# Relative-position attention on one core: the first pass of the first chunk is interleaved with its corrections, part of the second chunk's first pass moves into the first steps, and GpSimd clears two column ranges

## The chip, the cores and the metric

The kernel runs on one core of one Trainium2 chip. The metric is device microseconds of one execution; the kernel before took 2859.11 us as the median of three executions.

The core's engines have queues of their own and meet at semaphores. TensorE (PE in the profile, its weight loads PEld) multiplies into PSUM; VectorE (DVE), ScalarE (ACT) and GpSimd (POOL) do the rest; SyncE (SP) issues the transfers. Each engine works its instructions off in program order: whatever stands behind a waiting instruction waits too.

## The reference

Two batches of 2048 tokens with 256 channels pass through one post-norm layer:

```python
idx   = jnp.clip(pos[None, :] - pos[:, None], -MAX_REL, MAX_REL) + MAX_REL     # MAX_REL = 20
attn1 = jnp.einsum('bhqd,bhkd->bhqk', q, k)                                    # 16 heads of 16
attn2 = jnp.einsum('bhqd,qkd->bhqk', q, rel_k[idx])
attn  = jax.nn.softmax((attn1 + attn2) / scale, axis=-1)
w1    = jnp.einsum('bhqk,bhkd->bhqd', attn, v)
w2    = jnp.einsum('bhqk,qkd->bhqd', attn, rel_v[idx])
x     = layernorm(x + (w1 + w2) @ Wo.T + bo)
x     = layernorm(x + affine_layernorm(x + experts(x)))      # 2 of 8 experts for a batch
```

The score of a query and a key has a term of their distance, which differs from a constant only within 20 places of the diagonal. The kernel treats the constants as extra rows of the matrix product and the 41 diagonals as a *correction* in a narrow band.

## The kernel before, in words

Three parts follow each other: the projections (`project`), the attention (`attention`), the output projection with the experts (`experts`). The change touches the attention alone.

**Groups, chunks, steps.** Four heads make a group; there are 8 groups (4 per batch). A group's 2048 queries are cut into 4 chunks of 512, so there are 32 chunks. A chunk takes 16 steps, one for each tile of 128 keys, in an order that the table `ORDER` gives. In a step TensorE makes the scores of four heads (L765, 128 keys by 512 queries each), VectorE adds the correction where the tile lies near the diagonal (L988), ScalarE takes the exponential (L867), and TensorE multiplies the weights of the step before with the values (L784).

**The first pass.** The exponential needs each query's largest score, which a first pass finds ahead of time. It consists of *jobs* of kind "m": 64 for a chunk (4 heads, 4 query tiles of 128, 4 key ranges of 512). Such a job is a product of 512 columns on TensorE (L697); where the key range touches the band (`near_keys`), the job is *banded* and TensorE adds the correction with five or six small matmuls, or one (L705); then VectorE reduces the result to a maximum (L948). Of the 64 jobs of a group's first chunk 44 are plain and 20 are banded: 16 with five or six matmuls and four with one. In each query tile's four jobs the banded ones come last.

**The corrections.** A job of kind "d" (a *unit*) makes an eighth of the correction table `bt` for half a group: 16 small matmuls (L678), and then copies out of PSUM by ScalarE (L853, L854; units 0, 1, 3, 5) or by VectorE (L941, L944; units 2, 4, 6, 7). A job "r" turns the chunk's 64 row maxima (L713), VectorE copies them (L954), and three DMAs (L643) write them into rows of the query operand; the chunk's first scores wait for those rows.

**Banks and order.** All jobs share three PSUM banks in rotation: a job's product waits until the job three places before it has been taken out of its bank. `schedule()` writes the order of all jobs. Ahead of step 0 stand the 8 units of the first half-group, the first pass of chunk 0, its "r", and 16 jobs of chunk 1's first pass. Each step then carries four further jobs: before their products TensorE makes a head's scores (score, product, score, product, ...), then the corrections, then the values of the step before, then whatever other jobs the step has. So chunk n+1's first pass ends at step 11 of chunk n, where "r" follows, and step 12 begins the first pass of chunk n+2. The units of the next half-group stand at the ends of steps 4 to 11 of a group's first chunk (for its own second half) and of its third chunk (for the next group's first half). The last of them, unit 7 on VectorE, is thus the last job of step 11.

**The wait that the change touches.** In `maxima`, the first job of the first pass of a group's first or third chunk waits on TensorE until every unit of that half-group has been taken, whether that job needs the table or not:

```python
if job == first_pass(n)[0] and c in (0, 2):
    ...
    pe.wait_ge(s_atk, corrected_by_act(g, c // 2))
    pe.wait_ge(s_dtk, corrected_by_dve(g, c // 2))
```

In the program this is the first product of step 12, in the 15 places where the units stand in steps 4 to 11 (8 first chunks, 7 third chunks), and the first product of all.

**Clearing.** Two column ranges of `bt`, 64 by 32 elements a partition each, are never written by the units and are cleared: VectorE does it at the attention's start (L991, L992), and the first copies wait for `s_zero`.

Of the kernel before, what the change touches and what calls it, by code (L numbers as in the profile page):

```python
# [16 lines left out]
HG = 4  # L17
# [7 lines left out]
QC = S // CH  # L25
# [11 lines left out]
EDGE = 32  # L37
# [409 lines left out]
NCH = B * NG * QC  # L447
# [9 lines left out]
UNITS = P // KSTEP  # L457
BY_ACT = (0, 1, 3, 5)
TURNS = QT // TPC
LEAD = 4  # L460
# [101 lines left out]
def schedule():  # L562

    before = [("d", 0, 0, k) for k in range(UNITS)] + first_pass(0) + [("r", 0)] + first_pass(1)[:QC * LEAD]
    flow = [job for n in range(1, NCH) for job in first_pass(n)][QC * LEAD:]
    steps = [[] for _ in range(STEPS)]
    for t in range(STEPS):
        n, i = divmod(t, QT)  # L570
        g, c = divmod(n, QC)
        mine = steps[t]
        mine += flow[QC * t:QC * (t + 1)]
        if c == 0 and g and 1 <= i <= TURNS:
            mine.append(("w", g - 1, i - 1))
        if n + 1 < NCH and i == QT - LEAD - 1:
            mine.append(("r", n + 1))
        if c == 0 and g and i in (5, 7, 9, 11):
            mine.append(("t", g - 1, (i - 5) // 2))
        if c == 0 and QT - LEAD - UNITS <= i < QT - LEAD:  # L580
            mine.append(("d", g, 1, i - (QT - LEAD - UNITS)))
        if c == 2 and g + 1 < B * NG and QT - LEAD - UNITS <= i < QT - LEAD:
            mine.append(("d", g + 1, 0, i - (QT - LEAD - UNITS)))
    last = B * NG - 1
    after = [("w", last, k) for k in range(TURNS)] + [("t", last, k) for k in range(TURNS)]
    return before, steps, after


def attention(nc, t):
# [5 lines left out]
    with ExitStack() as ctx:  # L595
# [3 lines left out]
        bt = sb("bt", [P, QC, HG, TPC, WIN], F32)  # L599
# [67 lines left out]
        def _(pe):  # L667
# [14 lines left out]
            def maxima(job, j):  # L682
                _, n, h, i, kc = job
                g, c = divmod(n, QC)
                buf = g % 2
                q0 = P * (TPC * c + i)
                if job == first_pass(n)[0] and c in (0, 2):
                    if c == 0:
                        pe.wait_ge(s_k[buf], K_LOADS * (g // 2 + 1))
                        pe.wait_ge(s_init, 1)  # L690
                    pe.wait_ge(s_atk, corrected_by_act(g, c // 2))
                    pe.wait_ge(s_dtk, corrected_by_dve(g, c // 2))
                lo, hi = CH * kc, CH * (kc + 1)
                fresh = True
                for a, e, rows in ((lo, min(hi, q0), K_LEFT), (max(lo, q0), hi, K_RIGHT)):
                    if e > a:
                        mm = pe.matmul(sc[:, j % JOB_BANKS, a - lo:e - lo], qs[0:rows, buf, c, h, P * i:P * i + P],  # L697
                                       ks[0:rows, buf, h, a:e], start=fresh, stop=True, skip_group_check=True)
                        fresh = False
                return mm  # L700
# [97 lines left out]
            def in_turn(j, number):  # L798


                while number:
                    if JOBS[j][0] == "m":
                        quad_of_jobs(j, lambda h: None)
                        j, number = j + QC, number - QC
                    else:
                        job_on_pe(j).then_inc(s_job, 1)
                        j, number = j + 1, number - 1

            def quad_of_jobs(j, product):


                ends = []
                for h in range(HG):
                    product(h)
                    mm = job_on_pe(j + h)
                    if banded(j + h):
                        ends.append((j + h, mm))
                    else:
                        mm.then_inc(s_job, 1)
                for one, mm in ends:  # L820
                    close(one, mm)
# [19 lines left out]
        def _(act):  # L841
            def corrections(j):
                _, g, batch, k = JOBS[j]
                act.wait_ge(s_job, j + 1)
                if k == 0 and batch == 0:
                    act.wait_ge(s_zero, 1)
                    if g:
                        act.wait_ge(s_add, adds_before[QT * (QC * (g - 1) + 2)])
                if k == 0 and batch == 1 and g:
# [43 lines left out]
        def _(pool):  # L893
# [2 lines left out]
            pool.wait_ge(s_lower, 1)  # L896
            pool.affine_select(out=lower[:, :], in_=lower[:, :], compare_op=ALU.is_ge, fill=0.0, base=0,
                               pattern=[[1, MR]], channel_multiplier=-1).then_inc(s_lower, 1)
            pool.memset(bands_of[3 * EDGE:P, :, EDGE:2 * EDGE], 0.0).then_inc(s_init, 1)
            pool.wait_ge(s_init, 1)  # L900
            pool.memset(zeros[:, :], 0.0).then_inc(s_init, 1)
# [19 lines left out]
        def _(dve):  # L921
# [10 lines left out]
            def take(j):  # L932
# [4 lines left out]
                bank = sc[:, j % JOB_BANKS, :]  # L937
                if job[0] == "d":
                    _, g, batch, k = job
                    for dst, src in correction_moves(bt, bank, batch, k):  # L940
                        ins = dve.tensor_copy(dst, src)  # L941
                    if KSTEP * (k + 1) > P - MR:
# [44 lines left out]
                col = a - P * kt + EDGE  # L987
                dve.tensor_tensor(scores, scores, bt[:, kt // TPC, h, kt % TPC, col:col + e - a], ALU.add).then_inc(s_add, 1)  # L988

            corners = bt[:, :, :, :, :].rearrange("p c h i x -> p (c h i) x")  # L990
            dve.memset(corners[:, :, 0:EDGE], 0.0)  # L991
            chain.link(dve, dve.memset(corners[:, :, 5 * EDGE:6 * EDGE], 0.0))  # L992
            dve.wait_ge(s_lower, 2)
            dve.sem_inc(s_zero, 1)
            j = 0
            for job in before:
                take(j)
# [529 lines left out]
```

## Time and profile before

| what | value |
|---|---|
| median of three executions | 2859.11 us (2854.94 to 2861.26) |
| the profiled execution, its own time | 2857.13 us |
| its span, first to last instruction | 2855.3 us |
| TensorE busy | 2579.4 us, 90% |
| VectorE busy | 1874.6 us, 66% |
| ScalarE busy | 1371.4 us, 48% |
| GpSimd busy | 629.6 us, 22% |
| attention, from its first matmul | 173.4 us after the span's start |
| step 0 of chunk 0 begins | 245.8 us |

An engine's busy time is the time in which it has an instruction under way. Outside the span lie 1.8 us of the profiled execution. The page also gives the clock that TensorE was granted: 0.5 stands for its lower level of 1.2 GHz, 1.0 for 2.4 GHz.

### The profile page before, as it was taken

The page shows a single profiled execution, that of the slowest core. Times are in us where ns is not written, and L with a number is a line of the kernel's source. Part 1 is how long each engine was busy: PE and PEld are TensorE (multiplying, and loading weights), DVE is VectorE, ACT ScalarE, POOL GpSimd, SP SyncE. Part 2 cuts the span into 40 slices and gives each one's busy share as a digit, 9 for nine tenths or more (in the row PEclk, how much of TensorE's full clock was granted, in tenths as well). Part 3 has the DMA queues.
Part 4 walks back from the last instruction along what each step waited for, and adds up shares of the span by engine and source line. Part 5 has one row for each costly group of instructions (what it writes and reads, how often), then busy time and mean ns, then how long its engine had stood idle before and what let it go on. Part 6 is the DMA issues. An engine that isn't in the chain of part 4 may idle for free. (4 is left out here: it accounts for less than half of the span.)

```text
span 2855.3 us, 56926 instructions
## 1 busy us (share of the span) xinstructions
PE 2579.4 (90%) x23558; PEld 1328.8 (47%) x23558; DVE 1874.6 (66%) x3909; ACT 1371.4 (48%) x2556; POOL 629.6 (22%) x1309
## 2 busy tenths in 40 slices
PE   7769999999998999999999999999999569999996
PEld 4334344444444454444435444443543346666665
DVE  5578878788787878778787877888784322222112
ACT  3313556465555646555564655565468113232221
POOL 4330321122132112213211221222123101102112
PEclk9857999999999999999999999999999879999998
DMA  4920100120020002002100200210000330002000
GB/s 124 198 76 5 34 20 2 24 42 2 6 41 21 2 14 51 1 2 42 23 2 13 52 2 2 39 27 2 9 2 1 73 104 15 8 8 74 1 15 15
DMA packets 116758, 85.07 MB, mean 30 GB/s; under 512 B 64462, under 2 KB 111922, under 8 KB 116498
## 3 DMA queue, kind: packets, MB, share of 16 engines
q1 hardware_dynamic: 116498, 81.43, 12.6%
q8 instruction: 185, 3.03, 0.4%
q14 instruction: 75, 0.61, 0.1%
HBM read 54.06 MB, written 26.90 MB: 28 GB/s over the span
## 5 line engine op out<-in xcount | busy, mean ns | idle before, releaser
L867 ACT ACTIVATE pr<-st_ps 128x512 f32<-128x512 f32 x2048 | 1097.7, 603 | 758.5 <-PE st_ps L765 407.6
L948 DVE TENSOR_REDUCE mx<-sc_ps 128x1 f32<-128x512 f32 x2048 | 1313.0, 684 | 181.8 <-PE sc_ps L697 138.0
L697 PE MATMUL sc_ps<-ks,qs 102*128 102x512 bf16 (+7 forms) x2432 | 808.1, 361 | 78.6 <-DVE bt L944 70.7
L917 POOL COPY pw<-pr 32x128 f32<-32x128 f32 (+2 forms) x1136 | 453.6, 399 | 1569.6 <-ACT pr L867 1510.3
L765 PE MATMUL st_ps<-qs,ks 102*128 102x512 bf16 (+7 forms) x2432 | 791.8, 355 | 0.3
L784 PE MATMUL o_ps<-pr,vs 128*17 128x512 f32 (+9 forms) x5120 | 597.1, 519 | 0.6 <-ACT pr L867 0.6
L765 PEld LDWEIGHTS st_ps<-qs,ks 102*128 102x128 bf16 (+1 forms) x2432 | 232.9, 99 | 468.0 <-ACT pr L867 222.3
L697 PEld LDWEIGHTS sc_ps<-ks,qs 102*128 102x128 bf16 (+1 forms) x2432 | 233.6, 99 | 356.4 <-DVE mx L948 113.9
L705 PE MATMUL sc_ps<-ident,bt 128*32 128x32 f32 (+3 forms) x6016 | 257.2, 250 | 0.0
L1301 PE MATMUL hp_ps<-x1t,w1s 128*128 128x512 f32 x512 | 234.1, 612 | 20.7 <-ACT hid L1360 13.7
L705 PEld LDWEIGHTS sc_ps<-ident,bt 128*32 128x32 f32 x6016 | 185.0, 112 | 137.4 <-issue 136.7
L988 DVE TENSOR_TENSOR st_ps<-st_ps,bt 128x148 f32<-128x148 f32 (+2 forms) x704 | 183.5, 283 | 79.7 <-PE st_ps L765 72.4
L1312 PE MATMUL op_ps<-w2s,hid 128*128 128x256 f32 x1024 | 223.6, 379 | 0.0
L1451 DVE SCALAR_TENSOR_TENSOR y<-op_ps,wb,y 128x256 f32<-128x256 f32 x64 | 26.6, 478 | 293.0 <-PE op_ps L1312 293.0
L1360 ACT ACTIVATE hid<-hp_ps,b1s 128x512 f32<-128x512 f32 x128 | 86.2, 686 | 271.1 <-PE hp_ps L1301 270.9
L1312 PEld LDWEIGHTS op_ps<-w2s,hid 128*128 128x128 f32 x1024 | 194.5, 190 | 32.7 <-issue 7.0
L784 PEld LDWEIGHTS o_ps<-pr,vs 128*17 128x17 f32 (+1 forms) x5120 | 184.3, 100 | 27.8 <-issue 13.3
L1301 PEld LDWEIGHTS hp_ps<-x1t,w1s 128*128 128x128 f32 x512 | 98.7, 196 | 142.4 <-issue 112.4
L678 PEld LDWEIGHTS sc_ps<-qs,line 96*128 96x128 bf16 x2048 | 119.8, 115 | 75.1 <-DVE mx L948 38.8
L678 PE MATMUL sc_ps<-qs,line 96*128 96x32 bf16 x2048 | 138.1, 234 | 17.9 <-PEq L120 14.9
L941 DVE COPY bt<-sc_ps 32x512 f32<-32x512 f32 (+2 forms) x128 | 88.0, 688 | 45.8 <-PE sc_ps L678 44.7
L1209 POOL TENSOR_TENSOR z<-z,rows 128x256 f32<-128x256 f32 x32 | 27.0, 874 | 372.5 <-DVE z L1385 372.5
(156 smaller groups left out, 1267.0 us busy)
## 6 DMA issues: line engine op xcount, KB each, us to landing
qs<-q_parts SPq DMA_DIRECT2D x48, 256.0 KB, 4.1
ks<-k_parts SPq DMA_DIRECT2D x48, 256.0 KB
q_parts<-parts SPq DMA_DIRECT2D x32, 192.0 KB, 3.2
k_parts<-parts SPq DMA_DIRECT2D x32, 192.0 KB, 3.1
v_ones<-vst SPq DMA_DIRECT2D x8, 576.0 KB, 4.1
vs<-v_ones SPq DMA_DIRECT2D x8, 576.0 KB, 4.2
xn<-in_L_attn_hidden_states SPq DMA_DIRECT2D x8, 512.0 KB, 5.3
attended<-on SPq DMA_DIRECT2D x8, 512.0 KB, 5.1
```

The source lines that it names most:

```text
L678: mm = pe.matmul(sc[:, j % JOB_BANKS, w * i:w * (i + 1)], t["line"][:, P - 1 - r:2 * P - 1 - r], tiles[:, :, r], start=(i == 0), stop=True ...
L697: mm = pe.matmul(sc[:, j % JOB_BANKS, a - lo:e - lo], qs[0:rows, buf, c, h, P * i:P * i + P], ks[0:rows, buf, h, a:e], start=fresh, stop=T ...
L705: mm = pe.matmul(sc[EDGE * quad:EDGE * quad + EDGE, j % JOB_BANKS, a - CH * kc:a - CH * kc + n_k], bt[:, kt // TPC, h, kt % TPC, col:col + ...
L765: mm = pe.matmul(st[:, u % BANKS, a - CH * c:e - CH * c], ks[0:rows, buf, h, P * kt:P * kt + P], qs[0:rows, buf, c, h, a - CH * c:e - CH * ...
L784: mm = pe.matmul(ops[HP * h:HP * h + m, a - CH * c:e - CH * c], vs[:, buf, kt, VW * h:VW * h + m], pr[:, s % RING, h, a - CH * c:e - CH * ...
L867: act.activation(pr[:, s % RING, h, :], st[:, u % BANKS, :], ACT.Exp).then_inc(s_exp, 1)
L917: pool.tensor_copy(pw[dst:dst + k, :, :, q // EDGE % TPC, q // P], pr[src:src + k, s % RING, :, q - CH * c:q - CH * c + EDGE]).then_inc(s_ ...
L941: ins = dve.tensor_copy(dst, src)
L948: dve.tensor_reduce(mx[:, TPC * h + i, kc:kc + 1], bank, AX.X, ALU.max).then_inc(s_dtk, 1)
L988: dve.tensor_tensor(scores, scores, bt[:, kt // TPC, h, kt % TPC, col:col + e - a], ALU.add).then_inc(s_add, 1)
L1301: mm = pe.matmul(hp[:, f % 2, :], w1s[:, k, kk, P * f:P * f + P], x1t[:, b, kk, CH * c:CH * (c + 1)], start=(kk == 0), stop=(kk == KE - 1))
L1312: mm = pe.matmul(op[:, k, i // 2, E * (i % 2):E * (i % 2) + E], hid[:, m % 2, f, P * i:P * i + P], w2s[:, k, f, :], start=(f == 0), stop=( ...
```

## The change

Five edits, all in the attention.

1. `schedule()`: chunk 0's plain jobs are split from its banded ones. Ahead of step 0 now stand four plain jobs and a unit, eight times over, then the 12 other plain jobs, the 20 banded ones, and "r".
2. The 16 jobs of chunk 1 that stood there go into steps 0 to 3, which carry eight jobs instead of four.
3. `maxima`: the first job of a group's first chunk waits for its loaded queries and keys alone. The wait for the units stands before the first *banded* job: the fourth of the pass for a first chunk, the third for a third chunk.
4. `in_turn`: outside the four jobs woven into the scores, two banded jobs in a row run as a pair (two products, then both corrections); every other job runs by itself.
5. GpSimd clears the two column ranges, ahead of its other clearing; the units' copies wait for it.

```diff
-    before = [("d", 0, 0, k) for k in range(UNITS)] + first_pass(0) + [("r", 0)] + first_pass(1)[:QC * LEAD]
-    flow = [job for n in range(1, NCH) for job in first_pass(n)][QC * LEAD:]
+    plain = [job for job in first_pass(0) if not near_keys(job[1], job[3], job[4])]
+    rest = [job for job in first_pass(0) if near_keys(job[1], job[3], job[4])]
+    before = []
+    for k in range(UNITS):
+        before += plain[QC * k:QC * (k + 1)] + [("d", 0, 0, k)]
+    before += plain[QC * UNITS:] + rest + [("r", 0)]
+    flow = [job for n in range(1, NCH) for job in first_pass(n)]
...
-        mine += flow[QC * t:QC * (t + 1)]
+        units = 2 if n == 0 and i < LEAD else 1
+        mine += flow[QC * taken:QC * (taken + units)]
+        taken += units
...
-                if job == first_pass(n)[0] and c in (0, 2):
+                if job == first_pass(n)[0] and c == 0:
+                    pe.wait_ge(s_q[buf], Q_LOADS * (g // 2 + 1))
+                    pe.wait_ge(s_k[buf], K_LOADS * (g // 2 + 1))
+                if near_keys(n, i, kc) and job == [one for one in first_pass(n) if near_keys(n, one[3], one[4])][0] and c in (0, 2):
                     if c == 0:
-                        pe.wait_ge(s_k[buf], K_LOADS * (g // 2 + 1))
                         pe.wait_ge(s_init, 1)
                     pe.wait_ge(s_atk, corrected_by_act(g, c // 2))
                     pe.wait_ge(s_dtk, corrected_by_dve(g, c // 2))
...
-                    if JOBS[j][0] == "m":
-                        quad_of_jobs(j, lambda h: None)
-                        j, number = j + QC, number - QC
+                    if JOBS[j][0] == "m" and banded(j) and number >= 2 and JOBS[j + 1][0] == "m":
+                        quad_of_jobs(j, lambda h: None, 2)
+                        j, number = j + 2, number - 2
...
+            pool.memset(bands_of[:, :, 0:EDGE], 0.0).then_inc(s_zero, 1)
+            pool.memset(bands_of[:, :, 5 * EDGE:6 * EDGE], 0.0).then_inc(s_zero, 1)
+            pool.wait_ge(s_zero, 2)
...
-            dve.memset(corners[:, :, 0:EDGE], 0.0)
-            chain.link(dve, dve.memset(corners[:, :, 5 * EDGE:6 * EDGE], 0.0))
```

What stands in the engines' programs now, at three places. In these rows `sc_ps` is the jobs' banks, `st_ps` the scores', `bt` the correction table, `mx` the maxima; line numbers of the changed kernel are higher by 8 to 14 in these rows.

VectorE at the attention's start, before:

```order
L991 MEMSET bt 128x64x32
L992 MEMSET bt 128x64x32
L941 COPY bt<-sc_ps 128x32x16 x2
L941 COPY bt<-sc_ps 32x32x16 x2
L941 COPY bt<-sc_ps 64x32x16
L944 TENSOR_TENSOR bt<-sc_ps,lower 32x8x4 x4
```

And with the change:

```order
L962 TENSOR_REDUCE mx<-sc_ps 128x1 x12
L955 COPY bt<-sc_ps 128x32x16
L962 TENSOR_REDUCE mx<-sc_ps 128x1 x8
L955 COPY bt<-sc_ps 128x32x16
L962 TENSOR_REDUCE mx<-sc_ps 128x1 x8
L955 COPY bt<-sc_ps 32x32x16 x2
L955 COPY bt<-sc_ps 64x32x16
```

The clearing is gone, and reductions stand between the units that VectorE copies, where before all units came first.

TensorE in step 1 of chunk 0, from the values of step 0 on, before (the next step's scores, L765, follow at once):

```order
L779 MATMUL o_ps<-ks,zeros 128x512
L784 MATMUL o_ps<-pr,vs 18x512 x4
L765 MATMUL st_ps<-qs,ks 128x512
L697 MATMUL sc_ps<-ks,qs 128x512
L765 MATMUL st_ps<-qs,ks 128x512
```

And with the change:

```order
L789 MATMUL o_ps<-ks,zeros 128x512
L794 MATMUL o_ps<-pr,vs 18x512 x4
L707 MATMUL sc_ps<-ks,qs 128x512 x3
L707 MATMUL sc_ps<-ks,qs 128x384
L707 MATMUL sc_ps<-ks,qs 128x128
L715 MATMUL sc_ps<-ident,bt 32x32
L715 MATMUL sc_ps<-ident,bt 32x64
L715 MATMUL sc_ps<-ident,bt 32x96
L715 MATMUL sc_ps<-ident,bt 32x128 x2
L715 MATMUL sc_ps<-ident,bt 32x32
L775 MATMUL st_ps<-qs,ks 128x512
```

Four more products (one in two pieces) and their corrections stand between the values and the next scores.

TensorE at the start of step 12 of a group's first chunk, with the semaphores that each row waits for (`taken_by_dve` and `taken_by_act` count jobs taken out of their banks), before:

```order
L678 MATMUL sc_ps<-qs,line 128x32 [waits taken_by_dve]
L678 MATMUL sc_ps<-qs,line 128x32 x15
L765 MATMUL st_ps<-qs,ks 128x512 [waits exp_done]
L697 MATMUL sc_ps<-ks,qs 128x512 [waits taken_by_dve,taken_by_act]
L765 MATMUL st_ps<-qs,ks 128x512 [waits exp_done]
L697 MATMUL sc_ps<-ks,qs 128x512 [waits taken_by_dve]
```

And with the change:

```order
L686 MATMUL sc_ps<-qs,line 128x32 [waits taken_by_dve]
L686 MATMUL sc_ps<-qs,line 128x32 x15
L775 MATMUL st_ps<-qs,ks 128x512 [waits exp_done]
L707 MATMUL sc_ps<-ks,qs 128x512 [waits taken_by_dve]
L775 MATMUL st_ps<-qs,ks 128x512 [waits exp_done]
L707 MATMUL sc_ps<-ks,qs 128x512 [waits taken_by_dve]
L775 MATMUL st_ps<-qs,ks 128x512 [waits exp_done]
L707 MATMUL sc_ps<-ks,qs 128x512 [waits taken_by_dve,taken_by_act]
```

The instructions keep their order; the double wait moved from the first product of the step to the third. In a third chunk it moved to the fourth.

## Rows read from the trace of the kernel before

**Rows 1.** Page of the kernel before: busy us of each engine, its share, instructions
```profile
PE 2579.4 (90%) x23558; PEld 1328.8 (47%) x23558; DVE 1874.6 (66%) x3909; ACT 1371.4 (48%) x2556; POOL 629.6 (22%) x1309
```

**Rows 2.** What TensorE waited for: line, releaser: us in total, times, longest
```profile
PE sc_ps L697 <- DVE bt L944: 70.7, 31, 4.8
```

**Rows 3.** Timeline at steps 11, 12 of a third chunk: start, us, engine, line [idle, releaser]
```profile
410.57 0.38 PE L697 MATMUL sc_ps<-ks,qs 105*128 105x512 bf16 x1
...
410.79 0.38 PE L765 MATMUL st_ps<-qs,ks 102*128 102x512 bf16 x1
...
412.75 0.39 PE L697 MATMUL sc_ps<-ks,qs 105*128 105x512 bf16 x1 [1.57 <-DVE bt L944]
...
417.83 0.40 PE L765 MATMUL st_ps<-qs,ks 105*128 105x512 bf16 x1
418.04 2.09 DVE L941 COPY bt<-sc_ps 32x512 f32<-32x512 f32 x3 [0.67 <-PE sc_ps L678]
...
420.15 0.87 DVE L944 TENSOR_TENSOR bt<-sc_ps,lower 32x128 f32<-32x128 f32 x4
...
421.16 0.58 PE L697 MATMUL sc_ps<-ks,qs 102*128 102x512 bf16 x1 [2.94 <-DVE bt L944]
```

**Rows 4.** The same timeline at step 12 of a first chunk
```profile
548.58 0.61 PE L765 MATMUL st_ps<-qs,ks 102*128 102x512 bf16 x1
...
551.85 0.59 PE L697 MATMUL sc_ps<-ks,qs 105*128 105x512 bf16 x1 [2.66 <-DVE bt L944]
```

**Rows 5.** Stretches there: busy us (instructions) by engine, granted clock, DMA, GB/s
```profile
418.70:421.10 2.40, 0.00 (x0) 0.00 (x0) 2.28 (x7) 0.16 (x1) 0.00 (x0) 0.50 0.03 4
421.20:425.30 4.10, 4.10 (x21) 1.52 (x25) 2.34 (x4) 1.79 (x3) 0.00 (x0) 0.50 0.00 0
548.40:551.60 3.20, 0.79 (x8) 0.25 (x5) 2.95 (x8) 0.00 (x0) 0.00 (x0) 0.50 0.01 3
```

**Rows 6.** Timeline from the attention's start to its first reductions
```profile
173.39 2.93 PE L678 MATMUL sc_ps<-qs,line 96*128 96x32 bf16 x48 [14.90 <-PEq L120]
...
175.90 6.93 POOL L903 MEMSET pw<- 96x8192 f32 x1
...
177.93 0.69 DVE L941 COPY bt<-sc_ps 128x512 f32<-128x512 f32 x1 [0.17 <-DVE bt L992]
177.93 1.15 ACT L853 ACTIVATE bt<-sc_ps 96x512 f32<-96x512 f32 x4 [18.16 <-DVEq L994]
...
189.06 1.98 PE L697 MATMUL sc_ps<-ks,qs 102*128 102x512 bf16 x4 [4.83 <-DVE bt L944]
```

**Rows 7.** Timeline of the first pass, of its transposition, and of steps 0 and 4
```profile
227.11 2.48 DVE L948 TENSOR_REDUCE mx<-sc_ps 128x1 f32<-128x512 f32 x4 [0.20 <-PE sc_ps L705]
...
229.00 0.76 PE L705 MATMUL sc_ps<-ident,bt 128*32 128x64 f32 x12
...
229.69 2.06 PE L697 MATMUL sc_ps<-ks,qs 102*128 102x512 bf16 x5
...
234.56 0.48 PE L713 MATMUL sc_ps<-identb,mparts 128*16 128x128 bf16 x3 [2.14 <-DVE mparts L930]
...
235.51 1.85 SPq L643 DMA_DIRECT2D qs<-mt  x3
...
245.79 0.61 PE L765 MATMUL st_ps<-qs,ks 102*128 102x512 bf16 x1
...
259.16 0.39 PE L765 MATMUL st_ps<-qs,ks 102*128 102x512 bf16 x1
```

**Rows 8.** Stretch of the first products, columns as in rows 5
```profile
189.00:234.50 45.50, 43.37 (x260) 14.57 (x260) 40.77 (x69) 0.00 (x0) 0.00 (x0) 0.50 0.00 1
```

**Rows 9.** Page, groups: VectorE's copies of units, x count, busy us, mean ns
```profile
L941 DVE COPY bt<-sc_ps 32x512 f32<-32x512 f32 (+2 forms) x128 | 88.0, 688 | 45.8 <-PE sc_ps L678 44.7
```

**Rows 10.** Clearing on GpSimd, the same columns
```profile
L357 POOL MEMSET vst<- 128x2304 f32 x1 | 2.0, 2012 | 0.0
```

**Rows 11.** DMA issues: the row maxima, count, KB each, us from issue to landing
```profile
qs<-mt SPq DMA_DIRECT2D x96, 4.0 KB, 2.2
```

More of the change, by code:

```diff
@@ L562, in schedule @@
 def schedule():
-    before = [("d", 0, 0, k) for k in range(UNITS)] + first_pass(0) + [("r", 0)] + first_pass(1)[:QC * LEAD]
-    flow = [job for n in range(1, NCH) for job in first_pass(n)][QC * LEAD:]
+    plain = [job for job in first_pass(0) if not near_keys(job[1], job[3], job[4])]
[5 more added lines that the diff above has]
+    flow = [job for n in range(1, NCH) for job in first_pass(n)]
+    taken = 0
     steps = [[] for _ in range(STEPS)]
@@ L801, in in_turn, with quad_of_jobs @@
                 while number:
-                    if JOBS[j][0] == "m":
-                        quad_of_jobs(j, lambda h: None)
-                        j, number = j + QC, number - QC
+                    if JOBS[j][0] == "m" and banded(j) and number >= 2 and JOBS[j + 1][0] == "m":
+                        quad_of_jobs(j, lambda h: None, 2)
+                        j, number = j + 2, number - 2
                     else:
-                        job_on_pe(j).then_inc(s_job, 1)
+                        close(j, job_on_pe(j))
                         j, number = j + 1, number - 1
-            def quad_of_jobs(j, product):
+            def quad_of_jobs(j, product, number=HG):
                 ends = []
-                for h in range(HG):
+                for h in range(number):
                     product(h)
@@ L845, in corrections @@
                 if k == 0 and batch == 0:
-                    act.wait_ge(s_zero, 1)
+                    act.wait_ge(s_zero, 2)
                     if g:
@@ L939, in take @@
                     _, g, batch, k = job
+                    dve.wait_ge(s_zero, 2)
                     for dst, src in correction_moves(bt, bank, batch, k):
@@ L988, in add_band @@
                 dve.tensor_tensor(scores, scores, bt[:, kt // TPC, h, kt % TPC, col:col + e - a], ALU.add).then_inc(s_add, 1)
-            corners = bt[:, :, :, :, :].rearrange("p c h i x -> p (c h i) x")
-            dve.memset(corners[:, :, 0:EDGE], 0.0)
-            chain.link(dve, dve.memset(corners[:, :, 5 * EDGE:6 * EDGE], 0.0))
             dve.wait_ge(s_lower, 2)
-            dve.sem_inc(s_zero, 1)
             j = 0
```

## The prediction

> **What bounds the kernel now.** The page comes first: TensorE is busy for 90% of the span, VectorE for 66% [rows 1]. So TensorE's idle time is what to look for, and the list of its waits puts one releaser on top: a product of the first pass (L697) behind VectorE's last copy of a unit (L944), 70.7 us in 31 waits [rows 2]. The timeline shows them. At step 11 of a third chunk TensorE runs two scores and two products and a third score, then idles 1.57 us behind unit 6, whose bank the third product needs. At step 12 it makes a single score at 417.83 and idles 2.94 us, until unit 7 has left its bank at 421.02: there the first product waits [rows 3]. A first chunk's step 12 reads the same, with 2.66 us [rows 4]. Unit 7 makes 15 of the waits, unit 6 another 15; the last is the 4.83 us before the attention's first product [rows 6]. They add up to some 70.
>
> The granted clock, read over the same stretches, is at its lower level (0.50) inside the stall and in what follows; in a third chunk 4.1 us of back-to-back work after it still runs at 0.50 [rows 5]. In a first chunk it is there already when step 12 begins [rows 5].
>
> The second place is the attention's start. From 173.4 to 189.06 TensorE does nothing but units, waiting for VectorE's and ScalarE's copies [rows 6]. Then it makes products at 0.50 up to 245.79 [rows 7, 8]: four jobs take 2.68 us (227.01 to 229.69 on TensorE), VectorE busy for 2.48 of it [rows 7].
>
> **The moved wait, in 15 places.** The three banks decide what it is worth. The job three places before the step's first product is a reduction or a small job already taken; before the second stands the transposition's copy or the output job, also done; before the third stands unit 7. So with the wait gone from the first product, TensorE runs score, product, score, product, score and only then stands, where it stands at unit 6 today. The stall ends when it did, with unit 7. What is saved is the two products and two scores that no longer follow it. One stands 0.22 us behind the other at the higher clock (410.57, 410.79 [rows 3]): 4 x 0.215 = 0.86 us. At the lower clock 512 columns take 0.43, which gives 1.7; but if the clock comes back at the same moment in either kernel, what is ahead then is worth 0.86. I take 15 x 0.86 = **12.9 us less**. It becomes time because VectorE has room behind the stall (busy 2.34 of 4.1 us [rows 5]) and two reductions ready when unit 7 ends. Lower bound: nothing, if VectorE paced the steps behind. Upper bound: the rival on the clock.
>
> **The attention's start, followed in time.** TensorE's block opens at 173.39 [rows 6]; a product at the low clock takes 0.43 and its signal 0.2 [rows 7], so VectorE's first reduction starts at 174.0.
> - Plain jobs and units. VectorE reduces 44 jobs at 2.48 / 4 = 0.62 us [rows 7]: 27.3. Its four units are 8 copies of 0.688 [rows 9] and the masked corners, 0.87 for unit 7 [rows 3] and by estimate half of that for unit 6: 6.8. To this come waits for banks. GpSimd's two clearings of 2048 elements, by the 2.01 us of 2304 [rows 10], take 1.8 each, from 173.8 to 177.4; ScalarE's copies of unit 0 (1.15 and a shorter one [rows 6]) follow, and its bank is back near 178.8, after VectorE has emptied the other two: 1.3 us lost, 1.4 for unit 1 in the same way, 1.7 for the other six. 4.4 in all, between 0 and 8 x 1.4 = 11. End: 212.5.
> - Banded jobs. Here TensorE is slower than VectorE: 20 products of 0.43 and 16 corrections of 0.69 (229.00 to 229.69 [rows 7]; the four of one matmul go with them) are 19.6 against 20 x 0.62 = 12.4. End 232.2, last reduction and splitting 2.0, so the transposition comes at 234.2. Before, it came at 234.56 [rows 7]: what interleaving wins, gathering the corrections at the end takes back.
> - Row maxima. From the transposition to the first DMA issue passed 0.95 us, the third issue starts some 1.25 later [rows 7] and lands in 2.2 [rows 11]: 4.4. The 16 jobs of chunk 1 covered this; now it is bare. Step 0 starts at 238.6, 7.2 earlier than 245.79 [rows 7].
> - Steps 0 to 3. They took 259.16 - 245.79 = 13.4 us [rows 7]. Eight jobs a step make VectorE the slower engine: 32 x 0.62 = 19.8, 0.6 to the first, and 2 for the low clock that the idle wait leaves behind: 22.4, or 9.0 more.
>
> Step 4 then begins 1.8 us later than it did: **1.8 us more**. Bounds: with the clock up during the banded jobs 7.2 less there; with all four steps at the low clock 13.6 more (next part).
>
> VectorE's own clearing (until 177.9) goes; it is in the 174.0 above. GpSimd's later clearings move back by 3.6 us; the first to need them, ScalarE's weights for GpSimd, come after 238. Keys and queries of the first group landed before 173, and later groups' loads are awaited where they were, in step 12. Pairs and single jobs in `in_turn` move nothing outside steps 0 to 3. The units' new wait on VectorE has long been met after the start: 0.
>
> One page speaks against GpSimd here. VectorE's copy in the kernel before took 0.69 us from 177.93 on while GpSimd's 6.93 us clearing was under way [rows 6], the 0.688 that all copies take on average [rows 9]. The Trainium skill (SBUF — State Buffer, "Who interferes with whom") says that a VectorE copy can enter a mode in which it and GpSimd shut each other out for a whole instruction. By that, VectorE's first copy (near 184) would wait for the shifted 6.93 us clearing, until 186.6, and the sum would be some 2 us higher; by the row it is not.
>
> **Sum.** Against the profiled execution's own 2857.13 us, 2 below the median of 2859.11: 2857.1 - 12.9 + 1.8 = **2846 us**.
>
> **Rivals.**
> *The higher clock is kept or comes back sooner* (2832). Where the stall is cut by 0.86 us and more work precedes it, TensorE may stay at 2.4 GHz in the third chunks: 4.1 us at 0.50 [rows 5] cost 2.05, seven times 14. For it: there the idle time is cut from 2.94 to some 2.1 us. Against: in first chunks it is at 0.50 before step 12 [rows 5], and the remaining idle time is longer than the 1.57 behind unit 6, which stands just ahead of it. The Trainium skill (TensorE: Matmul & The Clock Gate, "Why this matters for your kernels") has idle gaps between bursts send the clock down and asks to close them; by that a shorter gap may do, and this is the rival's time.
> *The gain is given back* (2859). If VectorE, not TensorE, set the pace behind step 12, two reductions more or less would change nothing and only the start's 1.8 us stayed. Against: VectorE's 66% [rows 1] and its room behind the stall [rows 5].
> *The clock stays low* (2886). After a bare wait of 4 us the first steps start at 0.50 with VectorE-bound gaps between the products. A step of twelve 512-column matmuls (5.2), two corrections (1.4) and the values (3.3 less 8 x 0.22 and 0.35, doubled: 2.4) then takes 9.0; four take 36, not 22.4: 2860. Every further step at the low clock costs another 3.3; it is slower than before by 0.2% from the second one on, and through step 11 it is 26 more. Against: dense products brought the clock up before step 4, since 13.4 us for four steps is not a low-clock pace; for it: 45.5 us of nearly gapless products at 0.50 [rows 8].
>
> **Numbers.** The sum 0.55 (its own range 2840 to 2853), clock kept 0.18, given back 0.16, clock stays low 0.08, others on that side 0.03. A measurement of this kernel tells about 0.2%, 5.7 us, from no change. Faster: 0.52 of the first and the second, 0.70; same: the rest of the first and the third, 0.19; slower 0.11. The range reaches from 2830, beyond the second case, to 2860, the end of the third.
>
> **What would show it.** Right: TensorE's wait behind L944's successor falls from 70.7 to about 55 (15 x 0.9 less, and the 4.83 gone or turned); at step 12 three scores stand ahead of the stall, which is near 2 us; transposition near 234, step 0 near 239, step 4 near 261. Wrong: stalls still near 2.9, or the same stalls with steps behind them longer; a clock at 1.00 through the third chunks' step 12 or in the banded jobs; steps 4 to 11 at 0.50; first copies of units late behind GpSimd.

## The result, and the profile after

| | median | executions |
|---|---|---|
| before | 2856.74 us | 5, 2852.43 to 2861.26 |
| after | 2834.05 us | 5, 2828.65 to 2838.83 |
| ratio | 0.9919 | 95% interval 0.9900 to 0.9938 |

The change makes the kernel 22.7 us faster. The forecast was 11 less than the profiled execution before, 2846 us; its range holds the time. Below, the profiled executions are compared: 2857.13 us before, 2836.06 after.

The page's line of busy times, columns as in rows 1:

```profile
PE 2578.4 (91%) x23558; PEld 1325.4 (47%) x23558; DVE 1865.5 (66%) x3907; ACT 1370.5 (48%) x2556; POOL 633.2 (22%) x1311
```

What TensorE waited for, as in rows 2. L958 is the line that was L944:

```profile
PE sc_ps L707 <- DVE bt L958: 45.6, 32, 2.3
PE sc_ps L723 <- DVE mparts L943: 40.6, 32, 2.3
```

The wait behind units 6 and 7 falls from 70.7 us [rows 2] to 45.6, in one wait more.

Step 12 of the third chunk of rows 3, on TensorE, and the next step's first score:

```profile
411.49 0.60 PE L775 MATMUL st_ps<-qs,ks 105*128 105x512 bf16 x1
...
411.89 0.63 PE L707 MATMUL sc_ps<-ks,qs 102*128 102x512 bf16 x1
...
412.32 0.63 PE L775 MATMUL st_ps<-qs,ks 105*128 105x512 bf16 x1
...
412.75 0.63 PE L707 MATMUL sc_ps<-ks,qs 102*128 102x512 bf16 x1
...
413.17 0.63 PE L775 MATMUL st_ps<-qs,ks 105*128 105x512 bf16 x1
...
414.74 0.61 PE L707 MATMUL sc_ps<-ks,qs 102*128 102x512 bf16 x1 [0.93 <-DVE bt L958]
...
418.30 0.39 PE L775 MATMUL st_ps<-qs,ks 102*128 102x512 bf16 x1
```

Three scores and two products now stand ahead of the stall, as forecast; the stall is 0.93 us, where one near 2 was forecast. The whole step takes 418.30 - 411.49 = 6.81 us. In the kernel before, the next step's first score came here:

```profile
426.06 0.39 PE L765 MATMUL st_ps<-qs,ks 102*128 102x512 bf16 x1
```

so the step took 426.06 - 417.83 [rows 3] = 8.23 us. The first chunk of rows 4, after:

```profile
540.84 0.60 PE L775 MATMUL st_ps<-qs,ks 102*128 102x512 bf16 x1
...
544.12 0.58 PE L707 MATMUL sc_ps<-ks,qs 105*128 105x512 bf16 x1 [0.97 <-DVE bt L958]
...
547.83 0.39 PE L775 MATMUL st_ps<-qs,ks 102*128 102x512 bf16 x1
```

It takes 547.83 - 540.84 = 6.99 us. Before, the next step's score was this one, 8.75 us after the step's first [rows 4]:

```profile
557.33 0.61 PE L765 MATMUL st_ps<-qs,ks 102*128 102x512 bf16 x1
```

The attention's start, as in rows 6:

```profile
173.52 2.05 PE L707 MATMUL sc_ps<-ks,qs 102*128 102x512 bf16 x4 [14.98 <-PEq L120]
...
174.21 2.48 DVE L962 TENSOR_REDUCE mx<-sc_ps 128x1 f32<-128x512 f32 x4 [8.34 <-PE sc_ps L707]
...
179.35 6.92 POOL L916 MEMSET pw<- 96x8192 f32 x1
...
183.69 0.69 DVE L955 COPY bt<-sc_ps 128x512 f32<-128x512 f32 x1
```

And to step 0, as in rows 7:

```profile
203.69 7.18 PE L707 MATMUL sc_ps<-ks,qs 102*128 102x512 bf16 x13 [2.26 <-DVE bt L958]
...
210.80 1.30 PE L715 MATMUL sc_ps<-ident,bt 128*32 128x64 f32 x22
...
228.34 0.33 PE L723 MATMUL sc_ps<-identb,mparts 128*16 128x128 bf16 x3 [2.34 <-DVE mparts L943]
...
232.18 0.61 PE L775 MATMUL st_ps<-qs,ks 102*128 102x512 bf16 x1 [3.52 <-DMA qs<-mt]
```

Step 4's first score, which came at 259.16 before [rows 7]:

```profile
254.85 0.39 PE L775 MATMUL st_ps<-qs,ks 102*128 102x512 bf16 x1
```

Counted from the attention's first matmul, step 4 begins after 254.85 - 173.52 = 81.33 us, before after 259.16 - 173.39 = 85.77: 4.4 us less, where 1.8 more was forecast. This counting is used below, since that first matmul came anywhere from 166 to 174 us after the span's start in the kernels run here.

The steps from the first exponential of step 4 to the last of the attention, columns as in rows 5, in the kernel before:

```profile
259.60:2215.60 1956.00, 1836.11 (x20289) 857.25 (x20287) 1551.88 (x3166) 1151.74 (x2243) 453.63 (x1136) 0.97 0.09 18
```

and in the changed one:

```profile
255.30:2193.40 1938.10, 1844.71 (x20289) 857.45 (x20287) 1547.61 (x3168) 1150.63 (x2242) 453.77 (x1136) 0.96 0.09 18
```

They take 17.9 us less, where 12.9 was forecast. With the 4.4 of the start that is 22.3; outside these two stretches 1.2 went back (21.1 in all).

### The profile page after: what moved, and what is told of

Same layout as the page of the kernel before. It is cut to its first block and busy times, and to the rows that moved or that the text cites. A ratio compares the mean times of both kernels' runs of the same rounds, so it can differ in the third digit from the quotient of the medians.

```text
span 2834.2 us, 56999 instructions
## 1 busy us (share of the span) xinstructions
PE 2578.4 (91%) x23558; PEld 1325.4 (47%) x23558; DVE 1865.5 (66%) x3907; ACT 1370.5 (48%) x2556; POOL 633.2 (22%) x1311
## 5 line engine op out<-in xcount | busy, mean ns | idle before, releaser
L707 PE MATMUL sc_ps<-ks,qs 102*128 102x512 bf16 (+7 forms) x2432 | 803.9, 358 | 73.2 <-DVE bt L958 45.6
L794 PE MATMUL o_ps<-pr,vs 128*17 128x512 f32 (+9 forms) x5120 | 604.0, 524 | 0.6 <-ACT pr L877 0.6
L794 PEld LDWEIGHTS o_ps<-pr,vs 128*17 128x17 f32 (+1 forms) x5120 | 185.1, 100 | 28.0 <-issue 12.9
```

The costliest lines, as they stand in the source:

```text
L794: mm = pe.matmul(ops[HP * h:HP * h + m, a - CH * c:e - CH * c], vs[:, buf, kt, VW * h:VW * h + m], pr[:, s % RING, h, a - CH * c:e - CH * ...
```

## The experiments

### The moved wait alone, half of it, and the rest without it

`wait_only` is the kernel before with the third edit alone; `wait_second` moves the wait to the second product and no further; `start_only` is the changed kernel with the wait back on the first product inside the steps.

```diff
# wait_second, against the kernel before
-if job == first_pass(n)[0] and c in (0, 2):
...
+if job == first_pass(n)[1] and c in (0, 2):
# start_only, against the changed kernel
-if near_keys(n, i, kc) and job == [... banded jobs of the pass ...][0] and c in (0, 2):
+if job == ([... banded jobs of the pass ...] if n == 0 else first_pass(n))[0] and c in (0, 2):
```

> The kernel before with the moved wait alone (the first pass's wait for the units stands before its first banded job); the attention's start is as it was. Theory 1 (work moved ahead of the 15 stalls is what pays, the start gives some 4 us): step 4 begins where it did, the steps from 4 to 511 are shorter by 13 to 18 us, time 0.993 to 0.996 of before. Theory 2 (the start gives nearly all, and the places in the changed kernel are shorter only because it meets them at other moments of the clock): the steps are shorter by less than 6 us, time within 0.2% of before.

> The kernel before with the wait moved by one product only, to the second job of the first pass, so that one product and one score more run ahead of each stall instead of two and two. Theory 1: about half of what the wait moved to the third or fourth job gives, 6 to 9 us over the 15 places, time 0.997 to 0.998 of before; the idle time at step 12 of a third chunk is 2.94 less 0.43 to 0.86. Theory 2: no change beyond 0.2%. A third theory, that the gain is a threshold of the clock (a stall short enough keeps the high level): nothing here, all of it with two products.

> The changed kernel with the wait back before the first job of the pass in all 15 places inside the steps (at the very start it stays before the first banded job). Theory 1: step 4 of chunk 0 begins some 4 us earlier than in the kernel before, and that is all: 0.998 to 0.999 of before. Theory 2: 0.992 to 0.994, as in the changed kernel.

| kernel | median us | ratio to before, 95% | steps 4 to the end, against before |
|---|---|---|---|
| wait_only | 2838.59 | 0.9935 (0.9922 to 0.9948) | -24.7 |
| wait_second | 2844.57 | 0.9956 (0.9943 to 0.9969) | -12.1 |
| start_only | 2852.97 | 0.9985 (0.9976 to 0.9994) | +0.3 |

TensorE's waits behind units 6 and 7, as in rows 2, in `wait_only`:

```profile
PE sc_ps L699 <- DVE bt L946: 42.2, 32, 2.4
```

in `wait_second`:

```profile
PE sc_ps L699 <- DVE bt L946: 59.8, 31, 4.4
```

and in `start_only`:

```profile
PE sc_ps L707 <- DVE bt L958: 69.9, 32, 2.9
```

Half the work ahead of the stall brings a part of the gain (13.3 of 19.3 us in medians), none brings none inside the steps, and the start by itself brings some 5 us. So the gain is not all or nothing, as the third theory of `wait_second` had it. The two parts add up to the change within what these medians can tell: 19.3 and 4.9 against 22.7. The last column is of one execution each, and these were the fastest of their five: that of wait_only took 2827.84 us where the other four took 2838.4 to 2839.1, that of wait_second 2838.69 where the others took 2843.9 to 2846.4. In the steps both bring more than was expected of them (13 to 18 and 6 to 9 us). The size is open: 17.9 in the changed kernel and up to 24.7 here for what was priced at 12.9.

### The units one step earlier

```diff
-if c == 0 and QT - LEAD - UNITS <= i < QT - LEAD:
+if c == 0 and QT - LEAD - UNITS - 1 <= i < QT - LEAD - 1:
```

(and in the same way for third chunks), so that nothing at step 12 waits for a unit any more.

> The changed kernel with the eight units of each half-group one step earlier (steps 3 to 10 instead of 4 to 11), so that unit 7 no longer stands between the transposition and step 12. Theory 1: the stall at step 12 (near 1 to 2 us) goes, the one behind unit 7 moves to step 11 and is near 2 us where unit 6 now costs 1.6; 1 to 2 us less in each of 15 places, 2805 to 2820 us, 0.982 to 0.988 of before. Rival: VectorE paces steps 9 to 12 whatever the order, and the time is that of the changed kernel, 0.990 to 0.994.

Measured: 2834.21 us, ratio 0.9923 (0.9907 to 0.9940), the changed kernel's time and the one that the rival named. The stall did not go; unit 7's is now in step 11, and the waits behind L958 are 53.8 us in 32. A unit that occupies VectorE for 3 us costs its stall at either place.

### The start: the 16 jobs kept, the banded jobs mixed in, VectorE's clearing

`lead_kept` leaves the 16 jobs of chunk 1 ahead of step 0; `mixed` alternates the last 12 plain and the 20 banded jobs; `dve_clear` undoes the fifth edit.

```diff
# lead_kept, against the changed kernel
-before += plain[QC * UNITS:] + rest + [("r", 0)]
+before += plain[QC * UNITS:] + rest + [("r", 0)] + first_pass(1)[:QC * LEAD]
...
# mixed
+last = plain[QC * UNITS:]
+before += last[:2]
+for k in range(10):
+    before += last[2 + k:3 + k] + rest[2 * k:2 * k + 2]
# dve_clear
-pool.memset(bands_of[:, :, 0:EDGE], 0.0).then_inc(s_zero, 1)
+dve.memset(bands_of[:, :, 0:EDGE], 0.0).then_inc(s_zero, 1)
...
```

> The changed kernel, but the 16 jobs of chunk 1 stay ahead of step 0, behind the transposition, and steps 0 to 3 carry four jobs. Theory 1 (the 3.52 us wait for the row maxima is bare because these jobs left, and eight jobs a step make VectorE the slower engine): the 16 jobs run from 228.7 at 2.7 us for four if the clock goes down, 2.5 if it stays up, so step 0 begins near 239 instead of 232.2, but steps 0 to 3 take 13.4 us instead of 22.5, and step 4 begins 2 to 4 us earlier after the attention's first matmul than in the changed kernel (81.8 us after it). The steps from 4 on are unchanged, the time 2830 to 2833. Rival (moving the 16 jobs pays, because the steps have room for them on TensorE): step 4 begins 3 us later or more, the time 2837 or more.

> The changed kernel, but the last 12 plain jobs of the first pass and its 20 banded ones are mixed (one plain job, two banded, and so on) instead of 12 plain ones and then 20 banded. Theory 2 (gathering the banded jobs is what brought the clock up at 213, since TensorE, with the corrections, then has no gap): mixed, it stays at 0.50 as it did in the kernel before, where plain and banded jobs alternated for 45 us; the 32 jobs take 32 x 0.43 + 16 x 0.69 = 24.8 us from 203.7 and the transposition comes at 231, 2.5 later than in the changed kernel. Rival (any mix in which TensorE has more work than VectorE brings it up): VectorE sets the pace at 32 x 0.62 = 19.8 us sooner, the clock is at 1.00 before 213 and the transposition comes at 225 to 227. Both counted from an attention that begins at 173.5. One look, for the profile.

> The changed kernel with the two ranges cleared by VectorE again, ahead of its first reduction. Theory 1: VectorE's first reduction is late by its clearing, to some 4 us after the attention's first matmul, but ScalarE can copy unit 0 as early or earlier, and VectorE, which paces plain jobs and units, never makes up for it: step 4 begins 2 to 4 us later after the attention's first matmul than the 81.8 us of the changed kernel. Rival (the waits for unit 0's and unit 1's banks swallow it): within 1 us of 81.8. One look, for the profile.

`lead_kept`: 2829.64 us, ratio 0.9904 (0.9884 to 0.9925), not to be told from the changed kernel's. Step 4 begins 80.6 us after the attention's first matmul, 0.75 earlier, where 2 to 4 was expected: step 0 comes 7.6 us later, and steps 0 to 3, at 0.50 as they begin, take 14.3 us. So the second edit costs next to nothing and brings nothing that can be told: seven kernels run here, the changed one among them, have the same start up to step 4, and in their profiled executions step 4 begins after 81.3 to 84.4 us. The two longest, 84.4 in `start_filled` and `ahead_spread`, had the clock at 0.50 for longer in the banded jobs or in steps 0 to 3.

`mixed` refutes its theory 2. A stretch of its banded jobs, columns as in rows 5:

```profile
208.30:226.60 18.30, 13.77 (x184) 6.58 (x182) 16.36 (x27) 0.00 (x0) 0.00 (x0) 0.99 0.01 2
```

The clock is up from 208.3 on (0.99) without any gathering, earlier than in the changed kernel, where it rose at 213.2, and yet the transposition comes 54.9 us after the attention's first matmul, against 54.8. VectorE is the busier engine in both (16.36 of these 18.30 us, and 11.40 of 13.70 in the changed kernel); the rival's earlier transposition did not come either. Step 4 begins after 81.4 us. One execution, 2838.23 us.

`dve_clear`, VectorE at the start:

```profile
173.79 1.76 DVE L1003 MEMSET bt<- 128x2048 f32 x1 [8.30 <-POOL lower L907]
...
177.61 2.42 DVE L959 TENSOR_REDUCE mx<-sc_ps 128x1 f32<-128x512 f32 x4
```

Its first reduction starts 4.5 us after the first matmul, not 0.7, behind two clearings of 1.76, and step 4 begins after 84.65 us, 3.3 later than in the changed kernel. Theory 1 held in this execution: of the 4.4 us won at the start 3.3 go with the clearing that left VectorE. At step 4 that is hardly more than the spread of 3.1 above. VectorE's first copy has no such spread, and there it is plain: the copy comes 13.31 us after the first matmul, against 10.16 to 10.18 in all ten other kernels here whose GpSimd does the clearing, so 3.1 us. The interleaving itself (edits 1 and 4) was not run alone. One execution, 2835.65 us.

### The units ahead of the values

`units_ahead` issues a step's unit on TensorE ahead of the values of the step before; `ahead_spread` has the units in another order as well.

```diff
-if s:
-    sums(s - 1)
-in_turn(j + quad, mine - quad)
+ahead = sum(job[0] == "d" for job in steps[s])
+in_turn(j + quad, ahead)
+if s:
+    sums(s - 1)
+in_turn(j + quad + ahead, mine - quad - ahead)
# ahead_spread, besides
+SPREAD = (0, 2, 6, 1, 7, 3, 4, 5)
```

(`schedule` puts the unit first among a step's other jobs.)

> The changed kernel, with each unit of steps 4 to 11 issued on TensorE ahead of the values of the step before instead of behind them. Theory 1 (TensorE's work put ahead of a stall is worth its own time, up to the length of the stall): the eight value products, 1.74 us in the changed kernel at 407.46, then cover VectorE's copies of units 6 and 7, and unit 7 and the values cover the splitting of the maxima, so that the waits behind the masked corners (45.6 us in 32) fall to 15 or less, those of the transposition (40.6 us) to 15 or less, and the time by 25 to 45 us against the changed kernel's 2834, to 2790 to 2810. Rival (VectorE paces the two steps: four reductions of 0.62, a unit of 3.0 and the additions make some 6.2 us for it against some 5 for TensorE): the waits only move to other jobs, behind reductions, and the time is 2826 to 2840.

> As the kernel before it in this list, and the units in the order 0, 2, 6, 1, 7, 3, 4, 5, so that the two units with masked corners (6 and 7, 3.0 and some 2.6 us of VectorE) stand in steps 6 and 8 and no longer one behind the other in steps 10 and 11, beside the splitting. Theory 1: VectorE catches up between them; another 5 to 20 us less than with the units ahead alone. Rival (each unit costs its stall wherever it stands, as the units one step earlier did not change the time): within 5 us of the units ahead alone.

Measured: 2817.06 us, ratio 0.9858 (0.9837 to 0.9879), and 2815.13 us, 0.9853 (0.9831 to 0.9874). Both theories missed the first: 17 us less than the changed kernel, not 25 to 45 and not none. The order of the units brings no more, as its rival had it. `units_ahead` at the third chunk, where the three long waits stood:

```profile
404.96 0.39 PE L707 MATMUL sc_ps<-ks,qs 105*128 105x512 bf16 x1 [0.48 <-DVE bt L960]
...
408.87 0.33 PE L723 MATMUL sc_ps<-identb,mparts 128*16 128x128 bf16 x3 [0.47 <-DVE mparts L945]
...
411.78 0.61 PE L707 MATMUL sc_ps<-ks,qs 102*128 102x512 bf16 x1 [1.83 <-DVE bt L960]
```

and all its waits of this kind:

```profile
PE sc_ps L707 <- DVE bt L960: 35.8, 31, 2.3
PE sc_ps L723 <- DVE mparts L945: 31.1, 30, 2.3
...
PE sc_ps L707 <- DVE mx L964: 16.1, 39, 0.8
```

The two waits of 1.6 and 0.97 us are down to 0.48 and 0.47, but unit 7's has grown to 1.83, and waits behind reductions have come up. In sum these rows are 83.0 us; the changed kernel's are 45.6, 40.6 and 3.3, or 89.5. That accounts for 6.5 us, not 17. The rest goes with the clock:

```profile
255.00:2172.70 1917.70, 1835.46 (x20289) 849.54 (x20287) 1544.66 (x3168) 1151.36 (x2242) 454.75 (x1136) 0.99 0.09 18
```

0.99 instead of 0.96. Summed over the trace's record of the granted clock, these steps spent 136.5 us at 0.50 in the kernel before, 146.8 in the changed one and 34.1 here. Both of TensorE's times fall: its busy time in the steps from 1844.71 us to 1835.46, its idle time (the rest of the stretch) from 93.4 to 82.2.

### Useless work in the stalls

To tell the clock from the waits, `filled` takes nothing out of any stall and adds work: at each of the 15 places TensorE repeats scores that the real ones overwrite, six ahead of the stalled third product of steps 11 and 12, and four ahead of the transposition. `ahead_filled` adds six to `units_ahead`, at unit 7's stall.

```diff
+def fill(s, h, times):
+    pe.wait_ge(s_exp, u - BANKS + 1)
+    for i in range(times):
+        pe.matmul(st[:, u % BANKS, :], ks[0:K_LEFT, buf, h, P * kt:P * kt + P], qs[0:K_LEFT, buf, c, h, :], start=True, stop=True, ...)
...
 scores(s, h)
+if s // QT in FILLED and s % QT in (QT - LEAD - 1, QT - LEAD) and h == 2:
+    fill(s, 3, 6)
...
+if s // QT in FILLED and s % QT == QT - LEAD - 1:
+    fill(s + 1, 0, 4)
```

> The changed kernel with useless work in its stalls and nothing else changed: at the 15 places TensorE repeats scores of head 3 six times ahead of the stalled third product of steps 11 and 12, and scores of the next step's head 0 four times ahead of the transposition, each into the bank that the real scores overwrite next; 16 x 0.215 = 3.4 us a place at the higher clock, some 52 us of products in all. Theory 2 (what these places cost is in good part the clock that the stalls bring down, not their length): the time at 0.50 in the steps falls from 147 us to 60 or less, and the time by 8 to 25 us, to 2809 to 2826, although TensorE does more. Rival (only work taken out from behind a stall is worth anything; the stalls' ends are set by VectorE and the clock matters little): the time is 2832 to 2842, since products that outlast a stall are paid.

> The kernel with the units ahead of the values, with six repeated scores of head 2 ahead of the one long stall that is left, the second product of step 12, which waits 1.83 us behind unit 7. Theory 2: the 34 us at 0.50 in the steps fall below 20 and the time is 2 to 10 us less than 2817. Rival (what is left of the clock's fall there costs nothing): 2815 to 2820.

Measured: `filled` 2809.3 us, ratio 0.9821 (0.9802 to 0.9840); `ahead_filled` 2812.91 us, 0.9845 (0.9828 to 0.9862). `filled` at the third chunk, L785 being the repeated scores, L708 the products, L724 the transposition:

```profile
400.67 1.46 PE L785 MATMUL st_ps<-qs,ks 105*128 105x512 bf16 x6
402.40 0.39 PE L708 MATMUL sc_ps<-ks,qs 105*128 105x512 bf16 x1 [0.28 <-DVE bt L973]
...
404.63 1.04 PE L785 MATMUL st_ps<-qs,ks 105*128 105x512 bf16 x4
406.31 0.33 PE L724 MATMUL sc_ps<-identb,mparts 128*16 128x128 bf16 x3 [0.65 <-DVE mparts L958]
...
408.59 1.46 PE L785 MATMUL st_ps<-qs,ks 105*128 105x512 bf16 x6
410.72 0.39 PE L708 MATMUL sc_ps<-ks,qs 102*128 102x512 bf16 x1 [0.68 <-DVE bt L973]
```

The products fill the stalls, and 0.3 to 0.7 us of each is left. Its steps:

```profile
252.70:2161.20 1908.50, 1846.71 (x20530) 865.98 (x20527) 1546.07 (x3168) 1148.09 (x2243) 454.00 (x1136) 1.00 0.09 18
```

The clock is at 1.00 in all of them. With 240 more products TensorE is busy 1846.7 us, where the changed kernel's was 1844.7, and the steps take 29.6 us less. Theory 2 holds and its rival falls: some 25 us of the changed kernel's time are the clock that its stalls bring down. The transpositions of the other chunks, which were not filled, still wait up to 1.5 us each, and the clock stays up: one such wait by itself did not bring it down. For `ahead_filled` theory 2 holds within its bounds (17.1 us are left at 0.50, 4 us less), but its interval overlaps that of `units_ahead`.

### The moved wait alone, at the higher clock

`start_filled` is `filled` with the wait for the units back on the first product inside the steps, and eleven useless products ahead of it.

```diff
+if s // QT in FILLED and s % QT == QT - LEAD and h == 0:
+    fill(s, 1, 11)
```

> The kernel with the useless products in its stalls, but the wait for the units back on the first product inside the steps, with eleven repeated scores of head 1 ahead of it instead of six of head 3 ahead of the third product, so that the clock stays up in both. This is the moved wait alone, at the higher clock. Theory 1 with the term as forecast (four products of 0.215 a place, 15 places): 12.9 us more than the 2809 of the filled kernel, 2819 to 2825, and from step 4 to the last step 1921 us instead of 1908.4. Rival (the moved wait is worth the 18 to 25 us that it brought in the two kernels without filling, whatever the clock does): 2827 to 2834, and 1926 to 1933 us.

Measured: 2817.1 us, ratio 0.9865 (0.9844 to 0.9885); the same place:

```profile
409.52 2.53 PE L785 MATMUL st_ps<-qs,ks 105*128 105x512 bf16 x11
412.62 0.38 PE L708 MATMUL sc_ps<-ks,qs 102*128 102x512 bf16 x1 [0.56 <-DVE bt L975]
```

and its steps:

```profile
254.00:2172.50 1918.50, 1860.22 (x20604) 873.40 (x20602) 1548.28 (x3168) 1148.89 (x2243) 456.15 (x1136) 1.00 0.09 18
```

With the clock at 1.00 in both, the moved wait is worth 1918.5 - 1908.5 = 10.0 us, 0.67 a place. That is below the 12.9 forecast for it and far from the rival's 18 to 25. The medians are 7.8 apart, and the five executions of `filled` lie within 9 us.

## Why the prediction came out as it did

**The stall and what stands ahead of it: right.** Three scores ahead, the end set by unit 7, no gain given back by VectorE: `wait_only`, `wait_second` and `start_only` show a gain that grows with the work that was moved. The stall came out shorter than forecast (0.93 us and not near 2, the waits 45.6 us in all and not 55), since the four matmuls that moved ahead of it run at 0.50 there, 0.43 us one behind the other.

**Its size: mis-sized, because of the clock.** The step that failed is "if the clock comes back at the same moment in either kernel, what is ahead then is worth 0.86. I take 15 x 0.86". Where nothing but that counts, the term is 10.0 (`start_filled`), a little less than 12.9; these are two single executions, so the other 2.9 are not shown to be anything. But the clock does not come back at the same moment. The granted clock behind the stall in the kernel before, in the third chunk of rows 3 and the first of rows 4:

```profile
418.80:425.40 6.60, 4.24 (x22) 1.58 (x25) 4.63 (x10) 1.85 (x4) 0.00 (x0) 0.50 0.01 1
425.50:426.00 0.50, 0.50 (x8) 0.00 (x0) 0.23 (x1) 0.00 (x0) 0.00 (x0) 1.00 0.00 0
...
557.30:558.50 1.20, 1.20 (x4) 0.43 (x4) 0.09 (x1) 0.52 (x1) 1.01 (x4) 0.50 0.08 16
```

and in the changed one, with a stretch ahead of the third chunk's step 12:

```profile
407.80:411.20 3.40, 2.43 (x22) 0.84 (x15) 2.40 (x8) 0.98 (x2) 0.39 (x1) 0.50 0.00 0
411.20:418.00 6.80, 5.87 (x35) 1.81 (x32) 5.42 (x11) 2.39 (x4) 0.00 (x0) 0.50 0.02 4
541.00:547.60 6.60, 5.63 (x29) 1.40 (x26) 6.13 (x15) 2.28 (x4) 0.53 (x2) 0.50 0.00 0
```

In the third chunk the clock was up some 4.2 us after the stall's end before (421.16 [rows 3] to 425.4), and is 3.3 after it now (414.74 to 418.0). In the first chunk it was still down at 558.5, 6.6 us after the stall's end, and now it is up at 547.6, 3.5 after. So less of what follows runs at double price. From the stall's end to the next step's first score it took 426.06 - 421.16 = 4.90 us in the third chunk and takes 3.56, in the first 557.33 - 551.85 = 5.48 and 3.71: 1.34 and 1.77 less, nearer to the 1.7 that the prediction names for the lower clock than to the 0.86 that it took. The rival "the higher clock comes back sooner" was thus in part true, without the time at 0.50 becoming less: it was 136.5 us and is 146.8, but in these third chunks more of it lies ahead of the stall (407.8 to 411.2 above), where TensorE waits part of the time anyway. Counted from the wait behind unit 6 to the next chunk's transposition, thirteen of the 15 places gained 0.8 to 2.5 us; two first chunks, with 17 us at 0.50 around step 12, lost 1.9 and 1.3. That, and the spread of wait_only's executions, may be why one and the same edit measured 18 us in one kernel and 25 in the other. What decides at which places the clock falls early was not settled.

**The attention's start: sign wrong by 6.2 us.** Forecast and measured, by its own steps: plain jobs and units to 212.5, measured 210.8; banded jobs 19.6, measured 15.2 (to 226.0, where TensorE's wait of 2.34 begins); last reduction and splitting 2.0, measured 2.34; transposition 234.2, measured 228.34; row maxima bare 4.4, measured 3.84; steps 0 to 3 22.4, measured 22.7. The step that failed is "here TensorE is slower than VectorE": that holds at 0.50 alone, and the clock rose early in these jobs:

```profile
189.00:210.80 21.80, 17.69 (x86) 5.78 (x84) 21.24 (x41) 0.60 (x1) 0.00 (x0) 0.50 0.00 1
210.80:213.20 2.40, 2.40 (x32) 1.53 (x34) 1.29 (x3) 0.00 (x0) 0.00 (x0) 0.50 0.00 0
213.20:226.90 13.70, 10.79 (x188) 6.12 (x180) 11.40 (x18) 0.00 (x0) 0.00 (x0) 1.00 0.01 2
```

VectorE is busy for 11.40 of the 13.70 us at 1.00, TensorE for 10.79. The case of the bound, "with the clock up during the banded jobs", came, with 4.4 of its 7.2 us.

**GpSimd beside VectorE: right by the row.** VectorE's first copy at 183.69 took 0.69 us while GpSimd's clearing from 179.35 was under way. The Trainium skill (SBUF — State Buffer, "Who interferes with whom") ties this lock-out of copies to VectorE's two-port modes; outside them, the same section says, a VectorE instruction with at most one input in SBUF does not contend with GpSimd. The trace agrees with that: this copy reads PSUM and lost nothing. So the prediction's "would wait" does not follow from the section; a copy in such a mode is in no row shown here. The moved clearing is worth 3.1 us up to this copy.

**The other rivals.** The clock stays low through the first steps: steps 0 to 3 took 22.7 us, not 36. The gain is given back: no.

**The range held; the sum's own did not.** The measured 2834.05 us lies outside 2840 to 2853 and inside the stated range, which reaches down to 2830 for the rival on the higher clock (2832). That the time came out close to that rival's number is in part luck: the clock was not kept (0.96 in the steps, 0.97 before). Of the 10.0 us between the sum and the profiled execution 6.2 are the start's, which that rival leaves alone, 5.0 the steps', and 1.2 went back.

**What the forecast missed altogether** is how much there was to win at these places, 25 us beyond the change. The Trainium skill (TensorE: Matmul & The Clock Gate, "Why this matters for your kernels") asks to leave no long idle gap between bursts of matmuls, because it sends the clock down. `filled` agrees that gaps do, though those that it fills are short (0.3 to 2.0 us in the changed kernel's steps), several close together: with them filled the clock never falls in 1908.5 us. The prediction gave a kept clock 14 us and, rightly, little chance with this edit, which shortened one stall of three.

## What to carry to other kernels

In this kernel a short stall cost its length and, where several close together brought the clock down, part of the work behind it once more. Read the granted clock over the stretches behind a stall before pricing what is moved out of it, and price that work at either clock. If a stall can't be removed, useless products that end before it does can pay: here 240 of them took some 25 us off. And when an engine is idle in one stage (GpSimd here), clearing that stands ahead of a busy engine's first instruction can be worth most of its time: 3.1 us of 3.5 at VectorE's first copy.

## What was not expected of the hardware

More work on TensorE made the kernel faster: 2809.3 us against 2834.05, with the clock at 1.00 instead of 0.96 in the steps and 51.6 us (240 x 0.215) of products that nobody reads. And how long the clock is down differed between kernels whose steps are the same: they spent 129.7 us at 0.50 in `wait_only` and 146.8 in the changed kernel.
